# Layer 1 of a graph network: the reciprocals of a pair moved directly behind its merge

### What is the reference?

```python
h = jnp.maximum(_layernorm(x, axis=-1), 0.0)          # x: 100000 x 64
sums = segment_sum(edge_attr, src, num_segments=100000)   # 50000 edges x 64
counts = segment_sum(ones(50000), src, num_segments=100000)
v_e = sums / jnp.maximum(counts, 1.0)[:, None]
comb = jnp.concatenate([h, v_e, global_attr[batch]], axis=1)   # batch is all 0
out = _batchnorm(relu(comb @ W1 + b1), g1, bt1)       # mean and variance over all nodes
out = _batchnorm(relu(out @ W2 + b2), g2, bt2)
out = _batchnorm(relu(out @ W3 + b3), g3, bt3)
return x + out
```

### What was edited?

In the loop over the pairs, VectorE's reciprocals of pair k are issued directly behind the merge of pair k. The statistic of the second tile of pair k-3, which stood between the two, comes behind the reciprocals, where the statistic of the first tile of pair k-2 already stood.

```diff
             for k in range(PAIRS + 2):
                 merge(k)
+                inverse(k)
                 if k >= 3:
                     see(k - 3, 1, z1_ready, z1_seen)
-                inverse(k)
                 if k >= 2 and k < PAIRS:
                     see(k - 2, 0, z1_ready, z1_seen)
             average()
```

### What did one profiled run look like?

The page is one execution under the profiler, slowest core; times in us unless marked ns, Lnnn a source line. Parts: engine busy times, 40 slices in busy tenths (PEclk is TensorE's granted clock), DMA queues, the critical chain, the costliest instruction groups (busy, mean ns, idle before and its releaser), DMA issues.

```text
span 1362.2 us, 22287 instructions
## 1 busy us (share of the span) xinstructions
PE 942.3 (69%) x5190; PEld 655.8 (48%) x5190; DVE 925.8 (68%) x3460; ACT 732.8 (54%) x1672; POOL 722.7 (53%) x494
## 2 busy tenths in 40 slices
PE   2404487786777888787888866177777687775674
PEld 1303365565656666566666645055555421215553
DVE  4603478787778778787877753077887589895554
ACT  7403477676776777677677732022222267677800
POOL 5011278888888888888888888744445300000000
PEclk9855657767777666767666675589999889896666
DMA  8999956556556665566677653399788600006999
GB/s 319 406 352 396 350 93 125 103 95 114 108 103 99 114 111 95 109 135 134 138 149 145 116 98 18 43 369 337 260 273 273 206 33 0 1 1 245 419 419 391
DMA packets 138214, 248.48 MB, mean 182 GB/s; under 512 B 72572, under 2 KB 73532, under 8 KB 138172
## 3 DMA queue, kind: packets, MB, share of 16 engines
q1 hardware_dynamic: 75644, 208.37, 43.2%
q0 software_dynamic: 57344, 13.22, 16.9%
q10 hardware_dynamic: 5184, 26.36, 4.8%
HBM read 149.28 MB, written 98.61 MB: 182 GB/s over the span
## 4 chain that ended last, share of the span: by engine, by line
DMA 28%; POOL 25%; issue 15%; PE 12%; DVE 9%; SPq 6%; ACTq 3%; ACT 2%; DVEq 0%; POOLq 0%
POOL edge_sums L535 24%; DMA edge_sums<-Z 13%; DMA Z<-edge_sums 7%; PE ps L1262 7%; DMA Z<-in_x_dram 7%; SPq L378 3%; ACTq L1006 3%; DVE ps L845 2%; DVE work L829 2%; DVE Z L829 1%; DVE Z L600 1%; PE ps L1223 1%; PE ps L1144 1%; PE ps L1145 1%; ACT Z L965 1%
## 5 line engine op out<-in xcount | busy, mean ns | idle before, releaser
L535 POOL DMA_INDIRECT edge_sums<-Z x392 | 611.2, 1559 | 249.8 <-issue 112.0
L600 DVE TENSOR_SCALAR_CACHE_REDUCE Z<-Z 128x512 bf16<-128x512 int32 (+3 forms) x392 | 307.0, 783 | 0.0
L1127 PE MATMUL ps<-Z 128*128 128x512 bf16 (+3 forms) x392 | 117.5, 423 | 208.7 <-ACT Z L952 172.7
L980 ACT ACTIVATE Z<-work,small 128x64 f32<-128x64 f32 x718 | 248.5, 440 | 0.3 <-DVE small L739 0.3
L1144 PE MATMUL ps<-Z 128*128 128x66 f32 x784 | 217.9, 374 | 13.9 <-ACT Z L959 13.5
L1145 PE MATMUL ps<-Z 66*128 66x66 f32 x784 | 213.3, 368 | 0.0
L1144 PEld LDWEIGHTS ps<-Z 128*128 128x128 f32 x784 | 178.4, 280 | 28.9 <-ACT Z L959 19.2
L845 DVE BATCH_NORM_STATS2 ps<-Z (+2 forms) x294 | 181.1, 679 | 7.6 <-ACT Z L1094 7.3
L1127 PEld LDWEIGHTS ps<-Z 128*128 128x128 bf16 x392 | 47.2, 122 | 280.1 <-issue 228.0
L1145 PEld LDWEIGHTS ps<-Z 66*128 66x128 f32 x784 | 179.7, 282 | 0.0
L965 ACT COPY Z<-ps 128x264 f32<-128x264 f32 x98 | 37.3, 380 | 212.7 <-DMA edge_sums<-Z 196.4
(11 more groups left out here) (111 smaller groups left out, 1334.5 us busy)
## 6 DMA issues: line engine op xcount, KB each, us to landing
Z<-edge_sums SPq DMA_DIRECT2D x69, 520.0 KB, 5.0
edge_sums<-Z SPq DMA_DIRECT2D x36, 715.0 KB, 19.6
edge_sums<-Z ACTq DMA_DIRECT2D x36, 715.0 KB, 14.2
Z<-in_src_dram SPq DMA_DIRECT2D x48, 512.0 KB
Z<-in_x_dram SPq DMA_DIRECT2D x46, 512.0 KB, 10.1
out_dram<-Z SPq DMA_DIRECT2D x46, 512.0 KB, 9.6
work<-in_x_dram SPq DMA_DIRECT2D x89, 256.0 KB, 3.0
work<-edge_sums SPq DMA_DIRECT2D x26, 520.0 KB, 4.2
```

The lines of the kernel that those rows point to most:

```text
L535: nc.gpsimd.indirect_dma_start(out=tables[t], out_offset=bass.IndirectOffsetOnAxis(ap=target[b][:, j:j + 1], axis=0), in_=rows[b][:, j * L ...
L600: nc.vector.tensor_scalar(sel[h][:, t, t * P:H * P].rearrange("q (i p) -> q i p", p=P), cols[:, j:H * (h + 1), :], srcf[b][:, j:j + 1], 0. ...
L980: ins = nc.scalar.activation(h_tile[b][0:n, g * D:(g + 1) * D], tile[0:n, g * D:(g + 1) * D], ACT.Relu, bias=small[0:n, NSHIFT + b, g:g + ...
L1127: nc.tensor.matmul(ps[:, h, q], high_mid[b][:, j, :], sel[h][:, t, q], start=(t == 0), stop=(t == H - 1))
```

### What were the times without the change?

| what | value |
|---|---|
| median of three runs | 1366.6 us (1363.48 to 1367.62) |
| the profiled execution, its own time | 1364.53 us |
| its span in the profile | 1362.2 us |
| mean granted TensorE clock, of full speed | 0.728 |
| busy: TensorE, VectorE, ScalarE, GpSimd | 942.3, 925.8, 732.8, 722.7 us |
| layer 1: first merge starts | 886.81 us |
| layer 1: fold of its statistics (L858) starts | 1092.70 us |

### What was expected?

Layer 1 was taken as bound by a ring of VectorE, GpSimd and loads. 14 unwaited pairs x 0.47 = 6.6 us at most, some more from brief waits, less for loads: 5 us, later layers unchanged, 1361.5 us, range 1355 to 1366.5.

### What happened to the run time?

Change in run time: -1.2%.

| | before | after |
|---|---|---|
| median | 1365.3 us (1363.48 to 1367.62, 4 runs) | 1350.26 us (1348.88 to 1352.54, 4 runs) |
| ratio, 95% interval | | 0.9882, 0.9862 to 0.9902 |
| the profiled execution, its span | 1364.53 us, 1362.2 us | 1349.75 us, 1347.8 us |
| mean granted TensorE clock | 0.728 | 0.728 |
| first merge of layer 1 starts, its fold (L858) starts | 886.81, 1092.70 us | 886.32, 1077.19 us |

The kernel became 1.2% faster. Layer 1, from its first merge to its fold, went from 205.89 to 190.87 us, which is 15.0 us less; it also began 0.5 us earlier, and what comes after it took 1.1 us more (269.5 and 270.6 us), so the span fell by 14.4 us.

A forecast was written before the change was run, and what follows sets the result against it.

The forecast's parts named there:

- a ring: Layer 1: VectorE's merge is held until GpSimd's multiply ends; multiplies follow each other every 3.83 us.
- what VectorE does from the merge's end to the next multiply: Layer 1, merge end to multiply: 0.83 us with a statistic between, 0.36 us without; a held pair can gain 0.47 us.
- a period that falls from 3.83 to 3.36 us: Layer 1, held pairs: time from one multiply to the next falls from 3.83 to about 3.36 us.
- the number of pairs that gain: Layer 1, 900 to 1080 us: of 44 pairs 30 waited at least a little; 14 did not, giving 6.6 us at most.
- a merge which waited for its sums: VectorE in layer 1: 30 waits, 24.0 + 15.6 us; a merge starting after the previous pair's multiply gains nothing.
- merges which waited briefly and were still held: Layer 1: pairs that waited briefly for landing sums and were then still held give some more, without a number.
- loads that become the limit: Layer 1: where pairs run faster, loads become the limit and take some gain back; 5 us counted for the sum.
- strongest way to a slower kernel: Layer 1 loads overlap more, land later: about 24 two-pair steps each 0.15 us longer, 1370 us; over 0.3% slower 0.06.

### Why the prediction had the mechanism and missed the size

The prediction was right that the pairs of layer 1 run in a ring, a loop of waits between two engines: GpSimd's multiply of 1.90 us, the rest of VectorE's merge (the addition of the two tables) that the multiply holds (1.10 us), and what VectorE does from the merge's end to the next multiply. It gave 0.83 us for that with a statistic in it and 0.36 us without, and a period that falls from 3.83 to 3.36 us. Measured were 0.37 us and 3.37 us. This is the main cause of the outcome: a statistic of 0.69 us (for the batch norm) stood between the merge and its reciprocals, where it lengthened every turn of the ring by 0.465 us, and now runs beside the multiply, where VectorE's merge could not go on in any case. Of the 48 pairs, the 32 numbered 14 to 45 went from 126.10 to 112.14 us, which is 13.96 of the 15.0 us that layer 1 became shorter.

Two runs show that the place did it: with one more statistic ahead of the reciprocals the period rose to 4.43 us and the kernel took 1385.08 us, with the same statistic behind them the period stayed at 3.84 us and it took 1366.85 us, against 1364.48 us for the kernel before on the same chip. And a run shows that the hold is real: with a merge of the same length that reads one input from SBUF (the second table is not added), every merge took 1.24 us in place of up to 2.61, and the kernel took 1352.64 us with the statistic ahead of the reciprocals. With that merge and the statistic behind them it took 1347.97 us; of the difference between these two, 4.7 us with intervals that overlap, about 0.9 us can be placed in the chain of waits, and the rest is not explained.

By the Trainium skill, SBUF — State Buffer, section "SBUF: two separate sides", a VectorE instruction with two SBUF inputs and a GpSimd instruction that reads SBUF need the same pair of ports, and the one that starts first keeps it for its whole length. The traces agree for a merge that meets a running multiply: held merges end 1.10 us after the multiply ends, whenever they began, where a merge takes 1.24 us alone; no run here shows a multiply that meets a running merge. By the Trainium skill, SBUF — State Buffer, section "Who interferes with whom", a VectorE instruction with one SBUF input does not contend unless it runs in a mode of two ports, and the tensor-scalar form with an accumulated output is not one that does; here too the trace agrees, with 1.236 us for each.

The step that failed was the number of pairs that gain. The prediction said that a merge which waited for its sums (the tables' rows, loaded by DMA) and starts after the multiply gains nothing. It counted 30 waits among 44 pairs and was left with 14 pairs that had not waited, 14 x 0.47 = 6.6 us. It said that merges which waited briefly and were still held give some more, but put no number on them, and cut the sum to 5 us for loads that become the limit. In fact the 32 pairs gained 14.9 us less 0.9 us that the loads took back, and all of layer 1 gained 15.0 us; 1350.26 us lies below the range of 1355 to 1366.5 us.

Two things were wrong in that step. First, a wait for landing sums does not say that the load is the limit. In the 32 pairs of the kernel before 20 merges had waited, but 13 of these waits ended while the multiply still ran. Their merges were then held and ended with the ring: one, for example, waited 0.65 us, took 1.87 us and ended 1.10 us after the multiply. So 25 of the 32 merges took over 1.3 us and were held, worth 25 x 0.465 = 11.6 us; 7 took 1.24 us. The durations stood in the timeline of the kernel before. Second, even behind a landing that came late little was lost, as each load is released by the merge two pairs before: merges that end earlier send their loads earlier. The excess of the 32 pairs over the ring was 3.4 us before and 4.3 us after. What the prediction said of all waits was so in the first 14 pairs: there the merges from pair 5 on had waited and took 1.24 to 1.27 us, the DMA engines' share was 1.00, and all 14 pairs together gained only 0.84 us.

The prediction's strongest way to a slower kernel was that loads would overlap more and land later. They did not: the median from issue to landing of the loads into `Z` went from 5.0 to 4.6 us, while the rate from 937 to 1045 us rose from 271 to 304 GB/s.

### What carries over to other kernels?

When one operation shows two durations in the timeline, look for an instruction of another engine whose end it follows at a fixed distance. If there is one, as here (1.10 us), it is probably held by that one, and belongs with it into one ring, whose period is a sum over both engines. In such a ring put work that nobody waits for beside the instruction that holds, and ahead of it only what releases it. To count the turns that gain, go by where the operation ends and how long it takes, not by the number of waits before it; and a load that a turn of the ring releases is sent earlier when the ring turns faster. Here that worked at 304 GB/s, and hardly where the DMA engines' share was already 1.00, at 394 GB/s.

### What did the runs show of the hardware?

Time in which VectorE is held counts as busy in the profile: from 937 to 1045 us it was busy for 91.02 us with 28 merges, and with one-input merges for 78.40 us with 31 of them. An engine at 84% was thus not near its limit: with one more statistic per pair behind the reciprocals it was busy for 101.64 of the 108 us, and the period stayed at 3.84 us. The hold does not cover the whole instruction: a held merge needs 1.10 us after the multiply where it takes 1.24 us alone, so, as an estimate from these two numbers, about 0.14 us of it had passed before.
